# Expert tiles of a fused transformer kernel: the short second half of the down product in two passes instead of three

## The chip, the cores and the metric

One Trainium2 chip, one core. The metric is the device time of one execution in microseconds (us); lower is better.

## The reference

The reference is a network of twelve sublayers on x of 1024 rows by 256 features, held as two halves of 512 rows, in float32. Two of the sublayers, alike in weights, are a mixture of experts, with another attention between them. After a layer norm each row chooses 2 of 8 experts; each expert is a gated product with 176 inner features, and a shared expert of 352 inner features is added:

```python
g = silu(jnp.einsum('bsd,efd->bsef', x, Wg))
u = jnp.einsum('bsd,efd->bsef', x, Wu)
out_e = jnp.einsum('bsef,edf->bsed', g * u, Wd)
routed_out = jnp.einsum('bsed,bse->bsd', out_e, w_full)
return routed_out + shared_out
```

`Wg` and `Wu` are 8 x 176 x 256, `Wd` is 8 x 256 x 176. The result is added to x with factor 0.5.

## The kernel before

The kernel is written engine by engine: each engine has its own program, and the order is written out by hand, with semaphores between. x stays on chip for the whole run. The sublayers follow each other, and two halves of the rows (b = 0 and 1) alternate.

**Precision.** Every float32 operand of a product is split into a high part (type float32r) and a low part (the rest). A product takes three passes of TensorE, high x high, high x low and low x high (`mm3`, L283 to L285). `mm3c` strings several such triples over 128-row slices of the contraction, all into one accumulator in PSUM.

**The expert stage** (units 12/13 and 16/17, functions `pe_moe2`, `act_moe2`, `dve_moe2`, `pool_moe2`, `sp_moe2`). First come the router and the shared expert. The rows are then scattered into expert order in HBM, padded for each expert to tiles of 128 rows: 15 tiles for each half, 30 in a stage (`N2`), 60 in the kernel. The high and low parts of all experts' weights (`m_a` and `m_b`) lie on chip; the expert of a tile is known only at run time, so its weights are addressed through a register that PE loads (L927). For each expert the weights are 704 columns of gate and up, then two blocks of 256 columns of down: one for inner features 0 to 127, one for features 128 to 175, whose other 80 partitions are zero (`layout`, `a["ex2"]`).

**The tile loop** is a software pipeline. In iteration n PE does:
- `tile_x(n+1)`: two transposes of the gathered rows (L860)
- `tile_gu(n)`: gate and up, six passes of 352 columns (L283 to L285)
- `tile_h(n-1)`: two transposes of the inner activation `m_h` (L879); columns 176 to 255 of `m_h` are zero from a memset at the stage's start
- `tile_down(n-2)`: six passes of 256 columns (L283 to L285), three for each block of 128 inner features

ScalarE (ACT) makes the high part of the transposed rows (L973), silu of the gate (L979), the high part of the transposed activation (L985) and the copy of the result out of PSUM (L991). DVE makes the low part of the rows (`x_lo`, L1150), the product of silu and up (`h`, L1157) and the low part of the transposed activation (`h_lo`, L1164). SP loads gathered rows three to four tiles ahead and stores results. The transposed activations have two buffers each, `m_hTh` and `m_hTl`; these are parts of the tensors `xh` and `xl`, and the trace shows them under these names.

**Other work in the loop.** In the first stage, iterations 6 to 11 have a memset of 1536 columns on DVE (L1213). From iteration 19 on GpSimd (POOL) gathers results of the first half from HBM (L1245), and DVE adds them to x, two operations in each of four iterations (`dve_combine`, L1040), with statistics of the next layer norm after them.

Passes with other than 128 rows exist at other places: four transposes of 8 rows (L811) behind the router's product, the scores of the second attention with 48 rows (L1796), and 64-row products of the sparse weight's preparation (L2402).

Of the kernel before, what the change touches and what calls it, by code (L numbers as in the profile page):

```python
# [24 lines left out]
ALU = mybir.AluOpType  # L25
# [8 lines left out]
P = 128  # L34
NB = 2
T = 512
D = 256
TT = T // P
DC = D // P
# [12 lines left out]
FE, FS = 176, 352  # L52
CH0 = HID0 // P
SH_CH = -(-FS // P)
EW = 2 * DC * FE + 2 * D
NT = (2 * T + E * (P - 1)) // P
H = 16
# [54 lines left out]
def build(nc, a, out, stop=N_UNITS):  # L112

    with ExitStack() as ctx:
# [5 lines left out]
        def sem(name):  # L120
            if name in REUSED:
                name = REUSED[name][0]
            if name not in sems:
                sems[name] = ctx.enter_context(nc.semaphore(name))
            return sems[name]

        def since(name, count):

            return sem(name), REUSED.get(name, ('', 0))[1] + count
# [5 lines left out]
        ps = ctx.enter_context(nc.psum_tensor("ps", [P, 8, 512], F32))  # L135
# [40 lines left out]
        def f32(ap):  # L176
            return ap.bitcast(F32)
# [3 lines left out]
        def sublayer_tensors(**shapes):  # L181

            with ExitStack() as own:
                return [own.enter_context(nc.sbuf_tensor(name, shape, dt)) for name, (shape, dt) in shapes.items()]
# [8 lines left out]
        ex = small[:, 96:128].rearrange("p (i e) -> p i e", i=TT)  # L193
# [25 lines left out]
        (m_a, m_h, m_ts, m_y) = sublayer_tensors(  # L219
            m_a=([P, E * EW], F32R), m_h=([P, 2, D], F32), m_ts=([P, 2, FE], F32), m_y=([P, 2, D], F32))  # L220
        _a, m_hh, m_hl = sublayer_tensors(_m_a=([P, E * EW], F32R), m_hh=([P, 2, T], F32R), m_hl=([P, 2, T], F32R))
        _a, lgT_f = sublayer_tensors(_lg_a=([P, E * EW], F32R), lgT_f=([P, T], F32))
        lgT = lgT_f[0:E, :]
        _a, m_raw = sublayer_tensors(_m_pad=([P, 12000], F32), m_raw=([P, E * EW], F32))
        _a, m_b = sublayer_tensors(_m_pad2=([P, 12000], F32), m_b=([P, E * EW], F32R))
        _a, m_late = sublayer_tensors(_m_pad3=([P, 12000], F32), m_late=([P, 2 * TT, D], F32))
# [54 lines left out]
        def mm3(pe, o, l, r, start, stop):  # L281

            pe.matmul(o, l[0], r[0], start=start, stop=False, skip_group_check=True)  # L283
            pe.matmul(o, l[0], r[1], start=False, stop=False, skip_group_check=True)  # L284
            return pe.matmul(o, l[1], r[0], start=False, stop=stop, skip_group_check=True)  # L285

        def mm3c(pe, o, ls, rs):

            for c in range(len(ls)):
                last = mm3(pe, o, ls[c], rs[c], c == 0, c == len(ls) - 1)  # L290
            return last
# [8 lines left out]
        def acc(t):  # L300

            return ps[:, 6 + t // 2, (t % 2) * D:(t % 2 + 1) * D]
# [453 lines left out]
        def expert(t, e, rows=slice(0, P)):  # L756

            return t[rows, e * EW:(e + 1) * EW]

# [18 lines left out]
        def sw(j, at, n=P):  # L778

            k = j * (W_DOWN + D) + at  # L780
            if k < 2 * SLOT:
                return whf[:, k:k + n], wlf[:, k:k + n]
            return rch[:, k:k + n], rcl[:, k:k + n]
# [6 lines left out]
        def xt_full(t, n):  # L790
# [3 lines left out]
        m_hTh, m_hTl = [t[:, 1, :, :].rearrange("p c t -> p (c t)")[:, 2 * D:4 * D].rearrange("p (k n) -> p k n", k=2)  # L794
                        for t in (xh, xl)]

        def pe_moe2(pe, u):
# [30 lines left out]
            def gate(b, j):  # L828
                g = SH_CH * (2 * m + b) + j
                if g >= 2:  # L830
                    pe.wait_ge(*since("sh_silu", g - 1))
                mm3c(pe, ps[:, 2 + g % 2, :], [sw(j, W_GATE + c * P) for c in range(DC)], [xT(b, c) for c in range(DC)])\
                    .then_inc(sem("sh_gate"), 1)

            def up(b, j):
                g = SH_CH * (2 * m + b) + j
                if g >= 2:
                    pe.wait_ge(*since("sh_h", g - 1))
                mm3c(pe, ps[:, 4 + g % 2, :], [sw(j, W_UP + c * P) for c in range(DC)], [xT(b, c) for c in range(DC)])\
                    .then_inc(sem("sh_up"), 1)  # L840

            def down(b, j):
                g = SH_CH * (2 * m + b) + j
                if j == 0:
                    if b == 0:
                        units_done(pe, u)
                    else:
                        pe.wait_ge(*since("sh_res", TT * (2 * m + 1)))
                pe.wait_ge(*since("sh_lo", g + 1))
                for t in range(TT):  # L850
                    last = mm3(pe, acc(t), (m_hh[:, g % 2, t * P:(t + 1) * P], m_hl[:, g % 2, t * P:(t + 1) * P]),
                               sw(j, W_DOWN, D), j == 0 and t % 2 == 0, j == SH_CH - 1)
                last.then_inc(sem("sh_down"), 1)
# [28 lines left out]
            def tile_down(n, at):  # L882
                pe.wait_ge(*since("t_hlo", n + 1))
                if n < n0 + 2:
                    pe.wait_ge(*since("r2_pos", 2 * (m + 1)))
                else:
                    pe.wait_ge(*since("t_y", n - 1))
                mm3c(pe, ps[:, n % 2, 0:D],
                     [[t[:, n % 2, c * P:(c + 1) * P] for t in (m_hTh, m_hTl)] for c in range(2)],
                     [[t[:, bass.ds(at + (2 * DC * FE + c * D), D)] for t in (m_a, m_b)] for c in range(2)])\  # L890
                    .then_inc(sem("t_down"), 1)

            if m == 0:
                pe.wait_ge(sem("w_split"), RAW0["att2"] + 4)
# [26 lines left out]
            at = {}  # L921
# [7 lines left out]
            for n in range(n0 - 1, n0 + N2 + 2):  # L929
                if n + 1 < n0 + N2:  # L930
                    load(n + 1)
                    tile_x(n + 1)
                if n0 <= n < n0 + N2:
                    if n == n0:
                        pe.wait_ge(*since("m_blo", E * (m + 1)))
                    tile_gu(n, at[n])
                if n == n0 + N2 - 1:
                    pe.wait_ge(*since("t_xlo", n0 + N2))
                    pe_T(pe, u + 2)
                if n0 <= n - 1 < n0 + N2:  # L940
                    tile_h(n - 1)
                if m == 1 and n == n0 + N2 + 1:
                    pe_scale3(pe, 18)
                if n0 <= n - 2:
                    tile_down(n - 2, at.pop(n - 2))
            pe.wait_ge(*since("t_y", n0 + N2))

        def act_moe2(s, u):
# [9 lines left out]
            def chunk(b, j):  # L958
                g = SH_CH * (2 * m + b) + j
                s.wait_ge(*since("sh_gate", g + 1))  # L960
                if g >= 2:
                    s.wait_ge(*since("sh_lo", g - 1))
                s.activation(m_s[:, g % 2, :], ps[:, 2 + g % 2, :], ACT.Silu).then_inc(sem("sh_silu"), 1)
                s.wait_ge(*since("sh_h", g + 1))
                if g >= 2:
                    s.wait_ge(*since("sh_down", g - 1))
                s.activation(m_hh[:, g % 2, :], m_s[:, g % 2, :], ACT.Copy).then_inc(sem("sh_hi"), 1)
# [25 lines left out]
            def split(b, j):  # L993

                if m == 1 and SH_CH * b + j < 4:
                    for e in (0, 1):
# [50 lines left out]
        def dve_moe2(v, u):  # L1047
# [105 lines left out]
            def h(n):  # L1153
                v.wait_ge(*since("t_s", n + 1))
                if n >= 2:
                    v.wait_ge(*since("t_hT", n - 1))
                v.tensor_tensor(m_h[:, n % 2, 0:FE], m_ts[:, n % 2, :], ps[:, 4 + n % 2, FE:2 * FE], ALU.mult)\  # L1157
                    .then_inc(sem("t_h"), 1)

            def h_lo(n):  # L1160
                v.wait_ge(*since("t_hhi", n + 1))
                if n >= 2:
                    v.wait_ge(*since("t_down", n - 1))
                v.tensor_tensor(m_hTl[:, n % 2, :], ps[:, 6 + n % 2, 0:D], f32(m_hTh[:, n % 2, :]), ALU.subtract)\  # L1164
                    .then_inc(sem("t_hlo"), 1)

            dve_stats(v, u + 1)
            top(0)
# [1602 lines left out]
def layout(**t):  # L2771
# [25 lines left out]
    ex = np.zeros((E, P, EW), one)  # L2797
    gu = np.concatenate([f["L2_ffn_Wg"], f["L2_ffn_Wu"]], axis=1)
    ex[:, :, 0:2 * DC * FE] = gu.reshape(E, 2 * FE, DC, P).transpose(0, 3, 2, 1).reshape(E, P, 2 * DC * FE)
    wd = f["L2_ffn_Wd"].transpose(0, 2, 1)  # L2800
    ex[:, :, 2 * DC * FE:2 * DC * FE + D] = wd[:, 0:P]
    ex[:, 0:FE - P, 2 * DC * FE + D:] = wd[:, P:]
    a["ex2"] = ex
    a["moe2_consts"] = np.broadcast_to(np.concatenate([
        np.repeat(P * np.arange(4, dtype=one), E), np.repeat(np.arange(NT, dtype=one), E), np.ones(E, one)])[None], (P, 4 * E + NT * E + E))
# [79 lines left out]
```

## Time and profile before

| | us |
|---|---|
| median of 3 runs | 1246.28 |
| lowest, highest | 1245.73, 1247.02 |
| the profiled execution | 1253.06 |
| its span, first to last instruction | 1251.3 |
| mean granted clock of TensorE in it | 0.942 of full speed |

| engine | busy us | share |
|---|---|---|
| PE (passes) | 1097.6 | 88% |
| PEld (weight loads) | 941.7 | 75% |
| DVE | 845.9 | 68% |
| ACT | 616.0 | 49% |
| POOL | 556.7 | 44% |

Times of rows count from the first instruction. The two stretches of expert tiles lie from about 465 to 541 us and from about 780 to 854 us. A row of the timeline has the start, the duration, the engine, the line and the operation with the tiles it writes and reads, and in brackets the idle time before it and what ended it. Several equal instructions in a row are merged (x4), with the time from the first start to the last end. Passes of TensorE are pipelined: each lasts longer than the distance to the next one, so the rate is read from the starts. `48*128` is an operation with 48 rows and 128 columns of weights. A window's PEclk is the granted clock: 1.00 is 2.4 GHz, 0.50 is 1.2 GHz.

### The profile page before, as it was taken

What the parts mean: (1) busy time and instruction counts of PE and PEld (TensorE: products, weight loads), DVE (VectorE), ACT (ScalarE), POOL (GpSimd) and SP (SyncE); (2) the same over time, 40 slices, a digit from 0 to 9 for tenths busy, and PEclk for the clock granted to TensorE, in tenths of its full rate; (3) what the DMA queues carried; (4) which work ended last, traced back from release to release, by engine and by line L of the source; (5) the groups of instructions that cost most, each with busy time, mean ns of one, the idle gap of its engine ahead of it and who ended that gap; (6) DMA issues with size and microseconds to landing.
All of it is one profiled execution on the core that took longest, in us unless ns stands there. A gap on an engine that the chain in (4) does not pass through costs nothing.

```text
span 1251.3 us, 21657 instructions
## 1 busy us (share of the span) xinstructions
PE 1097.6 (88%) x6545; PEld 941.7 (75%) x6545; DVE 845.9 (68%) x2298; ACT 616.0 (49%) x1444; POOL 556.7 (44%) x664
## 2 busy tenths in 40 slices
PE   5887468999779989989979988996799998999996
PEld 4776357777667778867767766985699997899995
DVE  5577665778977857558867867555756565665666
ACT  2455734321112345557847864554555554555552
POOL 5476718742436450235524418423344443444430
PEclk9898869999889999989999997998899999999998
DMA  5125312230004023422521112343001010010101
GB/s 177 60 64 199 112 69 76 76 114 20 1 1 183 0 94 107 131 70 56 157 61 44 39 68 85 109 136 110 26 26 50 25 44 32 26 51 25 47 3 34
DMA packets 48466, 87.85 MB, mean 70 GB/s; under 512 B 9664, under 2 KB 28480, under 8 KB 47936
## 3 DMA queue, kind: packets, MB, share of 16 engines
q1 hardware_dynamic: 41248, 70.17, 17.8%
q0 software_dynamic: 5120, 13.83, 3.6%
q10 hardware_dynamic: 2016, 2.83, 0.7%
q8 instruction: 43, 0.70, 0.2%
q14 instruction: 39, 0.32, 0.1%
HBM read 61.24 MB, written 19.27 MB: 64 GB/s over the span
## 4 chain that ended last, share of the span: by engine, by line
PE 54%; DVE 17%; ACT 6%; issue 4%; POOL 3%; DMA 1%; SPq 0%; DVEq 0%; POOLq 0%; ACTq 0%
PE ps L283 16%; PE ps L285 15%; PE ps L284 15%; PE ps L1846 4%; DVE a_ptl L1870 3%; DVE a_p L1807 2%; ACT a_p L1815 2%; ACT a_pth L1862 2%; DVE x L1573 1%; PE ps L860 1%; PE ps L879 1%; DVE stats L329 1%; PE ps L419 1%; POOL raw L1245 1%; PE ps L1595 1%
## 5 line engine op out<-in xcount | busy, mean ns | idle before, releaser
L1833 POOL TENSOR_SCALAR a_p<-a_p,small 128x128 f32<-128x128 f32 (+3 forms) x256 | 132.7, 535 | 218.5 <-DVE small L1824 218.3
L1815 ACT ACTIVATE a_p<-a_p,small 128x128 f32<-128x128 f32 (+3 forms) x256 | 142.1, 557 | 78.5 <-DVE small L1807 76.2
L1870 DVE TENSOR_TENSOR a_ptl<-ps,a_pth 128x384 fp32r<-128x384 f32 (+1 forms) x192 | 106.7, 597 | 60.9 <-ACT a_pth L1862 60.5
L283 PE MATMUL ps<-xh,wh 128*128 128x512 f32 x304 | 127.1, 418 | 10.5 <-POOL wl L511 6.0
L284 PE MATMUL ps<-xl,wh 128*128 128x512 f32 x304 | 123.2, 405 | 0.0
L285 PE MATMUL ps<-xh,wl 128*128 128x512 f32 x304 | 122.8, 404 | 0.0
L1862 ACT ACTIVATE a_pth<-ps 128x384 fp32r<-128x384 f32 (+1 forms) x192 | 90.6, 525 | 58.3 <-PE ps L1846 58.1
L1807 DVE CUSTOM_DVE_ANT_0 a_p<-ps,maskrow 128x128 f32<-128x128 f32 (+3 forms) x256 | 112.0, 485 | 6.2 <-PE ps L285 3.3
L395 POOL TENSOR_TENSOR rstd<-veps,nhalf 128x4 f32<-128x4 f32 x24 | 26.0, 1085 | 184.1 <-DVE veps L339 184.1
L1846 PE MATMUL ps<-ident,a_p 128*128 128x128 f32 x640 | 86.0, 282 | 11.4 <-POOL a_p L1833 4.2
L480 POOL TENSOR_TENSOR wl<-raw,wh 128x256 fp32r<-128x256 f32 (+1 forms) x64 | 88.3, 1380 | 5.3
L283 PE MATMUL ps<-m_a,xh 128*128 x240 | 84.7, 353 | 4.4 <-DVE xl L1150 1.8
L1846 PEld LDWEIGHTS ps<-ident,a_p 128*128 128x128 f32 x640 | 72.9, 145 | 14.9 <-POOL a_p L1833 6.0
L478 POOL TENSOR_SCALAR wh<-raw 128x256 fp32r<-128x256 f32 (+1 forms) x64 | 45.7, 713 | 78.5 <-PE ps L285 78.2
L283 PEld LDWEIGHTS ps<-xh,wh 128*128 128x128 f32 x304 | 59.2, 195 | 26.2 <-POOL wl L511 7.8
L284 PE MATMUL ps<-m_b,xh 128*128 x240 | 73.9, 308 | 0.0
L285 PE MATMUL ps<-m_a,xl 128*128 x240 | 73.8, 307 | 0.0
L285 PEld LDWEIGHTS ps<-xh,wl 128*128 128x128 f32 x304 | 59.0, 194 | 14.6
L284 PEld LDWEIGHTS ps<-xl,wh 128*128 128x128 f32 x304 | 59.4, 195 | 11.0
L1573 DVE SCALAR_TENSOR_TENSOR x<-ps,small,x 128x256 f32<-128x256 f32 x128 | 61.8, 483 | 8.5 <-PE ps L285 2.2
L283 PE MATMUL ps<-drh,xh 128*128 (+2 forms) x160 | 61.0, 381 | 2.2 <-DVE x L1573 2.2
L285 PE MATMUL ps<-drh,xl 128*128 (+2 forms) x160 | 59.7, 373 | 0.0
(372 smaller groups left out, 3394.2 us busy)
## 6 DMA issues: line engine op xcount, KB each, us to landing
raw<-in_w SPq DMA_DIRECT2D x32, 384.0 KB
raw<-in_qk SPq DMA_DIRECT2D x16, 512.0 KB
raw<-moe_x SPq DMA_DIRECT2D x60, 128.0 KB
moe_y<-m_y SPq DMA_DIRECT2D x60, 128.0 KB
m_raw<-in_ex SPq DMA_DIRECT2D x8, 608.0 KB, 7.6
m_raw<-in_ex POOLq DMA_DIRECT2D x8, 608.0 KB, 4.2
raw<-in_v SPq DMA_DIRECT2D x16, 256.0 KB
moe_x<-drh SPq DMA_DIRECT2D x8, 480.0 KB
```

The lines of the kernel that those rows point to most:

```text
L283: pe.matmul(o, l[0], r[0], start=start, stop=False, skip_group_check=True)
L284: pe.matmul(o, l[0], r[1], start=False, stop=False, skip_group_check=True)
L285: return pe.matmul(o, l[1], r[0], start=False, stop=stop, skip_group_check=True)
L478: g.tensor_scalar(oh, raw[:, p, at:n], 1.0, 1.0, ALU.mult, ALU.mult).then_inc(sem("w_hi"), 1)
L480: g.tensor_tensor(ol, raw[:, p, at:n], f32(oh), ALU.subtract).then_inc(sem("w_split"), 1)
L1573: v.scalar_tensor_tensor(out=xt, in0=ps[:, 2 + t, e * D:(e + 1) * D], scalar=w_moe1[:, t, 2 * k + e:2 * k + e + 1], in1=xt, op0=ALU.mult, ...
L1807: v.tensor_tensor_reduce(p[:, par, P_AT[i]:P_AT[i + 1]], ps[:, bank, at:at + KEYS[i]], maskrow[:, T - KEYS[i]:T], 1.0, -NEG, ALU.add, ALU.min,
L1815: s.activation(p[:, par, P_AT[i]:P_AT[i + 1]], p[:, par, P_AT[i]:P_AT[i + 1]], ACT.Exp, bias=h_nmx[:, par, i:i + 1], scale=scale, accum_ou ...
L1833: g.tensor_scalar(pp, pp, h_inv[:, par, i:i + 1], 1.0, ALU.mult, ALU.mult).then_inc(sem("at_norm"), 1)
L1846: last = pe.transpose(ps[:, banks[f], at:at + P], p[:, par, P_AT[i] + kb * P:P_AT[i] + (kb + 1) * P], ident[:, :])
L1862: s.activation(dst, ps[:, bank, 0:cols], func, **how).then_inc(sem("at_fhi"), 1)
L1870: ins = v.tensor_tensor(dst, ps[:, bank, 0:cols], f32(hi), ALU.subtract)
```

## The change

The second block of the down product has only 48 inner features. The change puts them twice on the 128 partitions: at 0 to 47 and at 64 to 111.

- **Layout:** the 48 rows of `Wd` stand in the second block at partitions 0 and at 64 (`HF`). The block's size, and so every transfer, stays as it was.
- **`h`:** one operation of 176 columns becomes two: 128 columns, and the last 48 written twice (at columns 128 and 192 of `m_h`), through an input that repeats.
- **`h_lo`:** one operation of 256 columns becomes two: 128 columns into `m_hTl` as before, and for the second block only partitions 64 to 127, in place, in `m_hTh`. So the second block of `m_hTh` holds the high part above and the low part below.
- **`tile_down`:** three passes for the first block as before. For the second, one pass of 128 rows with `m_a` (high x high and low x high at once), and one of 64 rows with `m_b` (high x low).

```diff
--- before.py
+++ after.py
@@ -52,6 +52,7 @@
 FE, FS = 176, 352
 CH0 = HID0 // P
 SH_CH = -(-FS // P)
+HF = P // 2
 EW = 2 * DC * FE + 2 * D
 NT = (2 * T + E * (P - 1)) // P
 H = 16
@@ -885,10 +886,12 @@
                     pe.wait_ge(*since("r2_pos", 2 * (m + 1)))
                 else:
                     pe.wait_ge(*since("t_y", n - 1))
-                mm3c(pe, ps[:, n % 2, 0:D],
-                     [[t[:, n % 2, c * P:(c + 1) * P] for t in (m_hTh, m_hTl)] for c in range(2)],
-                     [[t[:, bass.ds(at + (2 * DC * FE + c * D), D)] for t in (m_a, m_b)] for c in range(2)])\
-                    .then_inc(sem("t_down"), 1)
+                o, tail = ps[:, n % 2, 0:D], m_hTh[:, n % 2, P:2 * P]
+                mm3(pe, o, [t[:, n % 2, 0:P] for t in (m_hTh, m_hTl)],
+                    [t[:, bass.ds(at + 2 * DC * FE, D)] for t in (m_a, m_b)], True, False)
+                pe.matmul(o, tail, m_a[:, bass.ds(at + (2 * DC * FE + D), D)], start=False, stop=False, skip_group_check=True)
+                pe.matmul(o, tail[0:HF], m_b[0:HF, bass.ds(at + (2 * DC * FE + D), D)], start=False, stop=True,
+                          skip_group_check=True).then_inc(sem("t_down"), 1)
 
             if m == 0:
                 pe.wait_ge(sem("w_split"), RAW0["att2"] + 4)
@@ -1154,15 +1157,22 @@
                 v.wait_ge(*since("t_s", n + 1))
                 if n >= 2:
                     v.wait_ge(*since("t_hT", n - 1))
-                v.tensor_tensor(m_h[:, n % 2, 0:FE], m_ts[:, n % 2, :], ps[:, 4 + n % 2, FE:2 * FE], ALU.mult)\
+                v.tensor_tensor(m_h[:, n % 2, 0:P], m_ts[:, n % 2, 0:P], ps[:, 4 + n % 2, FE:FE + P], ALU.mult)
+
+                def twice(t):
+                    return t.rearrange("p (o n) -> p o n", o=1).to_broadcast([P, 2, FE - P])
+
+                v.tensor_tensor(m_h[:, n % 2, P:2 * P].rearrange("p (o n) -> p o n", o=2)[:, :, 0:FE - P],
+                                twice(m_ts[:, n % 2, P:FE]), twice(ps[:, 4 + n % 2, FE + P:2 * FE]), ALU.mult)\
                     .then_inc(sem("t_h"), 1)
 
             def h_lo(n):
                 v.wait_ge(*since("t_hhi", n + 1))
                 if n >= 2:
                     v.wait_ge(*since("t_down", n - 1))
-                v.tensor_tensor(m_hTl[:, n % 2, :], ps[:, 6 + n % 2, 0:D], f32(m_hTh[:, n % 2, :]), ALU.subtract)\
-                    .then_inc(sem("t_hlo"), 1)
+                v.tensor_tensor(m_hTl[:, n % 2, 0:P], ps[:, 6 + n % 2, 0:P], f32(m_hTh[:, n % 2, 0:P]), ALU.subtract)
+                low = m_hTh[HF:P, n % 2, P:2 * P]
+                v.tensor_tensor(low, ps[HF:P, 6 + n % 2, P:2 * P], f32(low), ALU.subtract).then_inc(sem("t_hlo"), 1)
 
             dve_stats(v, u + 1)
             top(0)
@@ -2800,6 +2810,7 @@
     wd = f["L2_ffn_Wd"].transpose(0, 2, 1)
     ex[:, :, 2 * DC * FE:2 * DC * FE + D] = wd[:, 0:P]
     ex[:, 0:FE - P, 2 * DC * FE + D:] = wd[:, P:]
+    ex[:, HF:HF + FE - P, 2 * DC * FE + D:] = wd[:, P:]
     a["ex2"] = ex
     a["moe2_consts"] = np.broadcast_to(np.concatenate([
         np.repeat(P * np.arange(4, dtype=one), E), np.repeat(np.arange(NT, dtype=one), E), np.ones(E, one)])[None], (P, 4 * E + NT * E + E))
```

PE's instructions around the down product of one tile, before (L879 transposes of `m_h`, L860 transposes of the next raw tile):

```order
L879 MATMUL ps<-ident,m_h 128x128 x2
L283 ISA
L283 MATMUL ps<-m_a,xh 128x256
L284 REGISTER_ALU
L284 MATMUL ps<-m_b,xh 128x256
L285 MATMUL ps<-m_a,xl 128x256
L283 ISA
L283 MATMUL ps<-m_a,xh 128x256
L284 REGISTER_ALU
L284 MATMUL ps<-m_b,xh 128x256
L285 MATMUL ps<-m_a,xl 128x256
L927 TENSOR_LOAD m_tab
```

and in the change (lines from 283 on are one higher, later ones up to three; the size shown is the output's):

```order
L880 MATMUL ps<-ident,m_h 128x128 x2
L284 ISA
L284 MATMUL ps<-m_a,xh 128x256
L285 REGISTER_ALU
L285 MATMUL ps<-m_b,xh 128x256
L286 MATMUL ps<-m_a,xl 128x256
L892 ISA
L892 MATMUL ps<-m_a,xh 128x256
L893 REGISTER_ALU
L893 MATMUL ps<-m_b,xh 128x256
L930 TENSOR_LOAD m_tab
```

The third pass of the second block is gone, and its last pass (L893) stands directly before the next tile's load of the register and transposes.

DVE's instructions of a tile with a memset, before:

```order
L1213 MEMSET drh 128x1536
L1150 TENSOR_TENSOR xl<-ps,xh 128x256
L1157 TENSOR_TENSOR m_h<-m_ts,ps 128x176
L1164 TENSOR_TENSOR xl<-ps,xh 128x256
L1213 MEMSET drl 128x1536
```

and in the change:

```order
L1223 MEMSET drh 128x1536
L1153 TENSOR_TENSOR xl<-ps,xh 128x256
L1160 TENSOR_TENSOR m_h<-m_ts,ps 128x128
L1165 TENSOR_TENSOR m_h<-m_ts,ps 128x2x48
L1173 TENSOR_TENSOR xl<-ps,xh 128x128
L1175 TENSOR_TENSOR xh<-ps,xh 64x128
L1223 MEMSET drl 128x1536
```

Five operations stand where three stood; the order is the same.

## Rows read from the trace of the kernel before

**Rows 1.** The page, part 4: share of the last-ending chain by engine.
```profile
PE 54%; DVE 17%; ACT 6%; issue 4%; POOL 3%; DMA 1%; SPq 0%; DVEq 0%; POOLq 0%; ACTq 0%
```
**Rows 2.** Windows: stretch, us, busy us and count of PE, PEld, DVE, ACT, POOL, PEclk, DMA share, GB/s.
```profile
484.00:496.00 12.00, 11.80 (x84) 10.81 (x82) 10.66 (x20) 6.33 (x20) 0.00 (x0) 1.00 0.39 117
788.00:822.00 34.00, 34.00 (x245) 32.50 (x245) 17.86 (x49) 19.58 (x61) 7.90 (x6) 1.00 0.38 117
516.00:519.00 3.00, 3.00 (x14) 2.90 (x13) 2.15 (x7) 1.09 (x3) 2.08 (x4) 0.52 0.67 195
```
**Rows 3.** Timeline of PE, one ordinary expert tile (start us, us, engine, line).
```profile
501.69 0.38 PE L879 MATMUL ps<-ident,m_h 128*128 128x128 f32 x2
...
502.38 0.28 PE L284 MATMUL ps<-m_b,xh 128*128 x1
502.50 0.28 PE L285 MATMUL ps<-m_a,xl 128*128 x1
502.67 0.41 PE L860 MATMUL ps<-ident,raw 128*128 128x128 f32 x2
...
503.97 0.38 PE L879 MATMUL ps<-ident,m_h 128*128 128x128 f32 x2
```
**Rows 4.** Timeline of PE, four 8-row passes among 128-row ones.
```profile
433.76 0.40 PE L285 MATMUL ps<-xh,wl 128*128 128x512 f32 x1
434.08 0.41 PE L811 MATMUL ps<-ident,raw 8*128 8x8 f32 x4
434.43 0.50 PE L283 MATMUL ps<-xh,wh 128*128 128x512 f32 x1
434.76 0.40 PE L284 MATMUL ps<-xl,wh 128*128 128x512 f32 x1
435.00 0.39 PE L285 MATMUL ps<-xh,wl 128*128 128x512 f32 x1
```
**Rows 5.** Timeline of PEld, the same stretch.
```profile
434.42 0.19 PEld L283 LDWEIGHTS ps<-xh,wh 128*128 128x128 f32 x1
```
**Rows 6.** Timeline of PE, four 48-row passes between transposes and 128-row passes.
```profile
595.13 0.60 PE L1846 MATMUL ps<-ident,a_p 128*128 128x128 f32 x4
595.66 0.91 PE L1796 MATMUL ps<-a_sk,a_sq 48*128 48x128 f32 x4
596.50 0.50 PE L283 MATMUL ps<-a_pth,drh 128*128 128x512 f32 x1
596.83 0.40 PE L284 MATMUL ps<-a_ptl,drh 128*128 128x512 f32 x1
```
**Rows 7.** Timeline of PE, behind 64-row passes.
```profile
48.10 1.42 PE L2402 MATMUL ps<-d_small,d_atoms 64*128 64x8 f32 x6
49.45 0.58 PE L283 MATMUL ps<-wh,ffn_hh 128*128 128x256 f32 x1
49.83 0.41 PE L284 MATMUL ps<-wl,ffn_hh 128*128 128x256 f32 x1
50.05 0.41 PE L285 MATMUL ps<-wh,ffn_hl 128*128 128x256 f32 x1
```
**Rows 8.** Timeline of DVE, a tile with a memset.
```profile
482.27 1.34 DVE L1213 MEMSET drh<- 128x1536 f32 x1 [0.27 <-issue]
...
483.80 0.32 DVE L1157 TENSOR_TENSOR m_h<-m_ts,ps 128x176 f32<-128x176 f32 x1
484.04 0.42 DVE L1164 TENSOR_TENSOR xl<-ps,xh 128x256 fp32r<-128x256 f32 x1
484.73 1.34 DVE L1213 MEMSET drl<- 128x1536 f32 x1 [0.27 <-issue]
```
**Rows 9.** Timeline of DVE, h_lo of the tile of Rows 3.
```profile
502.53 0.42 DVE L1164 TENSOR_TENSOR xl<-ps,xh 128x256 fp32r<-128x256 f32 x1
```
**Rows 10.** Timeline of DVE, four 128-column operations in a row.
```profile
551.18 0.90 DVE L1996 TENSOR_TENSOR drl<-a_vf,drh 128x128 fp32r<-128x128 f32 x4
```
**Rows 11.** Timeline of DVE, a combine that waits for a gather.
```profile
521.02 0.48 DVE L1040 SCALAR_TENSOR_TENSOR x<-raw,small,x 128x256 f32<-128x256 f32 x1 [1.23 <-DMA raw<-moe_y,m_pos]
```

## The prediction

> **What bounds the kernel now.** I read the page first: TensorE (PE) holds 54% of the chain that ended last, VectorE (DVE) 17% [rows 1]. Then the windows inside the two stretches of expert tiles, which the change touches (some 72 us each, 30 tiles each). From 788 to 822 us PE is busy for all of 34.00 us at granted clock 1.00, DVE for 17.86 and ScalarE for 19.58 [rows 2]: there the tiles are bound by PE alone. Then one tile on PE's timeline [rows 3]: from one pair of transposes of `m_h` to the next is 503.97 - 501.69 = 2.28 us, and the passes of the down product begin 0.12 us apart (502.38, 502.50). The exception is six tiles of the first stretch that carry a memset of 1.34 us on DVE: memset to memset is 484.73 - 482.27 = 2.46 us [rows 8], and DVE is busy for 10.66 of 12 us [rows 2]. These are bound by DVE.
>
> **What the change removes.** One pass of 256 columns in each of 60 tiles, with its weight load. A pass takes PE 0.12 us [rows 3]. Taken alone that would be 60 x 0.12 = 7 us.
>
> **What it adds on PE.** The last of the five passes has 64 rows, with passes of 128 rows on both sides. The question is what a change of the row count costs. Rows of other stages tell it:
> - Into fewer rows: passes of 512 columns begin 0.24 us apart (434.76, 435.00), but the 8-row pass comes 434.08 - 433.76 = 0.32 us behind its forerunner [rows 4]: +0.08. For 48 rows, transposes begin (0.60 - 0.27)/3 = 0.11 us apart, with 0.27 as the length of the last, so the last of the four begins at 595.46, and the 48-row pass at 595.66 [rows 6]: +0.09.
> - Out again: the first 128-row pass is followed by the next only after 0.33 us instead of 0.24 (434.43 to 434.76) [rows 4]: +0.09. Its weight load began at 434.42, with the pass and not one pass ahead of it [rows 5], so it lies open. The same stands behind 48 rows (596.50 to 596.83) [rows 6].
> - Whole excursion, 8 rows: from 433.76 to 434.76 is 1.00 us; two passes of 0.24 and four small ones of 0.07 ((0.41 - 0.20)/3) make 0.76: +0.24. Whole excursion, 48 rows: 0.09 in; the four passes of 128, 256, 384 and 512 columns take 596.50 - 595.66 = 0.84 us, where 1280 columns at 0.24 per 512 are 0.60: +0.24; 0.09 behind: +0.42.
> - 64 rows show it only at half the clock: the first 128-row pass behind them takes 49.83 - 49.45 = 0.38 us, the next 0.22 [rows 7]: +0.16.
>
> For one 64-row pass I add: 0.09 in, 0.09 for its own load, which can't start ahead, 0.09 for the way out, 0.09 for the load of the transpose behind it: 0.36. Off goes 0.04, as the transposes already begin 0.17 us behind the down product and not 0.12 [rows 3]. Less the pass saved, 0.36 - 0.04 - 0.12 = **+0.20 us a tile**. Bounds: 0.24 - 0.12 - 0.04 = +0.08 (8-row excursion) and 0.42 - 0.12 = +0.30 (48-row excursion). I stay at 0.20, since 48 rows are nearest to 64, but that run has four passes and ours one. Times the 54 tiles that PE bounds: **+10.8 us** (4.3 to 16.2).
>
> The Trainium skill (TensorEngine Tiling (Array Packing), "Key Properties") says that changing the tiling mode drains TensorE. If the drain were all, only the 0.09 in and 0.09 out would be paid, and a tile would take 0.18 - 0.12 = 0.06 us more; rows 5 show that an open weight load comes on top.
>
> **What it adds on DVE.** `h` is two operations instead of one, of 128 and 96 columns, and `h_lo` two of 128 columns. Four operations of 128 columns take 0.90 us, with 0.285 for the last, so 0.205 us apart [rows 10]. `h` to `h_lo` was 0.24 and becomes 2 x 0.205 = 0.41; `h_lo` to the memset was 0.69 and becomes 0.205 + 0.69 - (0.42 - 0.285) = 0.76 [rows 8]. That is +0.24 a tile. No row shows an operation that starts at partition 64. If it overlaps neither neighbour (0.08 each, the difference of 0.285 and 0.205) and the memset's neighbour loses its overlap too (1.34 - 1.25), it is up to +0.48. I take 0.32, one overlap lost.
> - In the six memset tiles this is the bound: 2.46 + 0.32 = 2.78 us against 2.28 + 0.20 on PE. 6 x 0.32 = **+1.9 us** (1.4 to 2.9).
> - In ordinary tiles it is hidden: DVE is busy half the time [rows 2], and `h_lo` ends at 502.95 [rows 9], 1 us ahead of the transposes at 503.97 behind which its product stands [rows 3]. `h_lo` would end some 0.35 us later. Without that cover it would cost 0.32 in each tile. In the tiles with combines (two operations of 0.5 us) DVE and PE come to about the same.
>
> The Trainium skill (VectorE: DVE Perf Modes, "Two Vector instructions with no wait between them") holds an operation whose input starts in another quadrant until all earlier ones have finished; by it the memset tiles would be at the upper end, +2.9 us.
>
> **What hides some of it.** In a combine DVE waits up to 1.23 us for a gathered row [rows 11]; a slower tile lets the gather land in time. Two or three such waits of this size or less in both stretches: **-1.3 us** (0 to 2.2). No weights, no DMA sizes and no semaphore waits change: the weight row block is loaded at full height before and after.
>
> **Sum.** 10.8 + 1.9 - 1.3 = +11.4, rounded to +11.5 us. The profiled execution took 1253.06 us (span 1251.3), 6.8 us or 0.5% above the median of 1246.28, so its like would be 1264.6, and the median **1257.8 us**. What a measurement can tell from no change is about 0.2%, 2.5 us.
>
> **Rivals.**
> - The row count costs nothing beside other work, and the pass saved is real. For it: the pass has the same columns and its load the same length. Against it: rows 4 to 7, every change of rows in the trace shows the cost. Time: some 46 tiles, without those of memset or combine, x -0.12 = -5.5, +1.9 for memsets, +0.5 for combines: -3.1, 1243.2 us. It decides when both changes together cost less than 0.12 us. By the Trainium skill (TensorE: Matmul & The Clock Gate, "LDWEIGHTS (loading the stationary operand)") the load goes by columns, the rows don't matter; that would lead here. Chance 0.12.
> - The changes of rows cost just what the pass gives (0.12 to 0.16, since part of the drain lies in the 0.05 that the transposes lag anyway, and the 64-row load is pulled ahead). Only the 0.6 of DVE net of waits stays: 1246.9 us. Chance 0.06.
> - The clock falls. With memset tiles of 2.78 us PE idles for some 0.3 us in each. At the lower level (granted clock 0.52) 14 passes start in 3 us, 4.7 per us, against 245 in 34, 7.2 per us [rows 2], so a stretch of the six tiles (17 us) at 1.2 GHz would make a tile of 2.48 us one of 3.8: +1.0 x 6 = +6 on top, 1263.8 us. Against it: the same tiles ran at 2.46 with PE waiting now and the clock stayed 1.00. Chance 0.08.
> - The forecast as summed: 0.74.
>
> **Numbers.** The forecast's own range is 1246.28 + 4.3 + 1.4 - 1.3 = 1250.7 to 1246.28 + 16.2 + 2.9 = 1265.4. The range of 8 in 10 reaches down to 1249 and up to 1266; left out is the first rival, the second, and the tip of the third. Faster by over 0.2%: 0.12. Within 0.2%: 0.05. Slower: 0.83.
>
> **What would show it.** On PE: five passes, 60 fewer; the transposes of the raw tile (L861) start about 0.3 us behind the 64-row pass and its load starts with it; an ordinary tile takes 2.4 to 2.5 us. On DVE: memset to memset 2.7 to 2.9 us. Wrong would be ordinary tiles of 2.1 to 2.2 us (first rival), a clock below 1.00 through the memsets (third), or PE idle in ordinary tiles with DVE as the releaser.

## The result and the profile after

| | us |
|---|---|
| kernel after, median of 4 runs | 1258.3 (1255.55 to 1261.29) |
| kernel before, 4 runs on the same chip | 1246.01 (1241.36 to 1247.02) |
| ratio after / before | 1.0113 (95%: 1.0089 to 1.0136) |
| profiled execution after, its span | 1255.55, 1253.7 |

The change makes the kernel slower by 1.1%, 14 us by the ratio (11 to 17), 12.3 by the medians. The page of the profile of the kernel after, busy time by engine and the chain that ended last:

```profile
PE 1097.8 (88%) x6485; PEld 931.8 (74%) x6485; DVE 864.1 (69%) x2418; ACT 618.5 (49%) x1444; POOL 556.5 (44%) x664
...
PE 54%; DVE 18%; ACT 6%; issue 3%; POOL 2%; DMA 1%; SPq 1%; DVEq 0%; POOLq 0%; ACTq 0%
```

60 passes are gone, and yet PE is busy as long as before; DVE has 120 more operations and 18.2 us more work. The chain's shares answer to [rows 1]: one point went to DVE.

An ordinary tile on PE's timeline (answers to [rows 3]; L893 is the 64-row pass, L861 the transposes of the next raw tile, L880 those of `m_h`):

```profile
500.97 0.38 PE L880 MATMUL ps<-ident,m_h 128*128 128x128 f32 x2
...
501.43 0.28 PE L286 MATMUL ps<-m_a,xl 128*128 x1
501.54 0.28 PE L892 MATMUL ps<-m_a,xh 128*128 x1
501.75 0.38 PE L893 MATMUL ps<-m_b,xh 64*128 x1
502.06 0.44 PE L861 MATMUL ps<-ident,raw 128*128 128x128 f32 x2
502.25 0.41 PE L284 MATMUL ps<-m_a,xh 128*128 x1
...
503.31 0.27 PE L880 MATMUL ps<-ident,m_h 128*128 128x128 f32 x1
```

The tile takes 503.31 - 500.97 = 2.34 us; ten tiles of the second stretch have a mean of 2.35, before 2.235. The starts tell where: the last 128-row pass is followed after 0.21 us instead of 0.12 (+0.09), the 64-row pass after 0.31 (0.12, the distance of two full passes, and +0.19). Its load and the next, on PEld (answers to [rows 5]):

```profile
501.75 0.18 PEld L893 LDWEIGHTS ps<-m_b,xh 64*128 64x128 f32 x1
502.06 0.20 PEld L861 LDWEIGHTS ps<-ident,raw 128*128 128x128 f32 x2
```

Both loads begin with their passes: they lie open. From the transposes to the next pass it is 502.25 - 502.06 = 0.19 us. In the kernel before, the pass behind the transposes at 502.67 [rows 3] is this one, 0.23 us later:

```profile
502.90 0.42 PE L283 MATMUL ps<-m_a,xh 128*128 x1
```

But the tile of rows 3 is one of the longer ones. Ordinary tiles of the kernel before take anything from 2.11 to 2.37 us. One of 2.13 (480.74 - 478.61):

```profile
478.61 0.38 PE L879 MATMUL ps<-ident,m_h 128*128 128x128 f32 x2
...
479.43 0.28 PE L285 MATMUL ps<-m_a,xl 128*128 x1
479.55 0.38 PE L860 MATMUL ps<-ident,raw 128*128 128x128 f32 x2
479.69 0.41 PE L283 MATMUL ps<-m_a,xh 128*128 x1
...
480.74 0.38 PE L879 MATMUL ps<-ident,m_h 128*128 128x128 f32 x2
```

Here the transposes follow at once (0.12) and the next pass 0.14 us behind them. Beside this tile the transposes of the change cost 0.05 more (0.19 against 0.14; the pair takes 0.44 instead of 0.38). The change's ordinary tiles hardly vary: nearly all take 2.35 us.

A tile with a memset on DVE (answers to [rows 8]):

```profile
479.46 1.34 DVE L1223 MEMSET drh<- 128x1536 f32 x1 [0.38 <-issue]
480.83 0.42 DVE L1153 TENSOR_TENSOR xl<-ps,xh 128x256 fp32r<-128x256 f32 x1
481.17 0.28 DVE L1160 TENSOR_TENSOR m_h<-m_ts,ps 128x128 f32<-128x128 f32 x1
481.37 0.25 DVE L1165 TENSOR_TENSOR m_h<-m_ts,ps 128x96 f32<-128x96 f32 x1
481.53 0.28 DVE L1173 TENSOR_TENSOR xl<-ps,xh 128x128 fp32r<-128x128 f32 x1
481.82 0.29 DVE L1175 TENSOR_TENSOR xh<-ps,xh 64x128 fp32r<-64x128 f32 x1
482.50 1.34 DVE L1223 MEMSET drl<- 128x1536 f32 x1 [0.38 <-issue]
```

3.04 us instead of 2.46. The memset now sits 0.38 us behind its forerunner and not 0.27, the first half of `h_lo` is followed after 0.29 and not 0.20, and the operation behind the memset no longer overlaps it.

Two further places differ. In the second stretch a combine waits longer for its gathered row, PE stands still behind it, and the clock falls to its lower level. DVE and PE of the kernel after, then its windows (columns as in [rows 2]):

```profile
836.84 0.48 DVE L1043 SCALAR_TENSOR_TENSOR x<-raw,small,x 128x256 f32<-128x256 f32 x1 [1.56 <-DMA raw<-moe_y,m_pos]
```
```profile
838.10 0.43 PE L284 MATMUL ps<-m_a,xh 128*128 x1 [1.46 <-DVE xl L1153]
```
```profile
836.00:838.00 2.00, 0.64 (x3) 0.27 (x3) 0.94 (x3) 0.75 (x2) 0.00 (x0) 1.00 0.32 108
838.00:840.00 2.00, 1.90 (x9) 1.84 (x10) 1.67 (x6) 0.28 (x1) 0.00 (x0) 0.70 0.26 66
840.00:842.00 2.00, 2.00 (x9) 1.55 (x9) 1.46 (x5) 0.80 (x3) 0.00 (x0) 0.50 0.00 0
```

And between the first stretch and the scores of the second attention a transfer lands later, so that PE waits; in the kernel after, and below it before:

```profile
549.55 0.91 PE L1806 MATMUL ps<-a_sk,a_sq 48*128 48x128 f32 x4 [2.44 <-DMA a_sk<-a_kh]
```
```profile
551.67 0.90 PE L1796 MATMUL ps<-a_sk,a_sq 48*128 48x128 f32 x4 [1.20 <-DMA a_sk<-a_kh]
```

Stretches of the profiled executions, us, read from PE's timeline: the tiles from the first to the last transposes of `m_h`, the way from these to the first scores, and from the last of the second stretch to PE's last pass. `after_again` is a second profile of the same kernel, from the experiments below.

| | first tiles | to the scores | second tiles | end |
|---|---|---|---|---|
| before | 68.6 | 13.2 | 66.9 | 395.4 |
| after | 71.7 | 17.5 | 71.6 | 395.2 |
| after_again | 72.5 | 15.2 | 71.2 | 395.1 |

The 68.6 holds the window at granted clock 0.52 [rows 2]; the same kernel with its memsets spread (`before_spread`) has 65.0, of which the shorter memset tiles explain 1.3. So the lower level also came inside the tiles before the change, in the first stretch; in `after` it came in the second. The 17.5 holds 7 us at the lower clock that `after_again` does not have.

### The profile page after: what moved, and what is told of

Same layout as the page of the kernel before. It is cut to its first block, busy times and chain, and to the rows that moved or that the text cites. A ratio compares the mean times of both kernels' runs of the same rounds, so it can differ in the third digit from the quotient of the medians.

```text
span 1253.7 us, 21657 instructions
## 1 busy us (share of the span) xinstructions
PE 1097.8 (88%) x6485; PEld 931.8 (74%) x6485; DVE 864.1 (69%) x2418; ACT 618.5 (49%) x1444; POOL 556.5 (44%) x664
## 4 chain that ended last, share of the span: by engine, by line
PE 54%; DVE 18%; ACT 6%; issue 3%; POOL 2%; DMA 1%; SPq 1%; DVEq 0%; POOLq 0%; ACTq 0%
PE ps L284 16%; PE ps L285 14%; PE ps L286 14%; PE ps L1856 3%; DVE a_ptl L1880 3%; DVE a_p L1817 2%; ACT a_p L1825 2%; ACT a_pth L1872 1%; PE ps L861 1%; DVE x L1583 1%; PE ps L893 1%; DVE stats L330 1%; PE ps L1605 1%; PE ps L880 1%; PE ps L420 1%
## 5 line engine op out<-in xcount | busy, mean ns | idle before, releaser
L284 PE MATMUL ps<-m_a,xh 128*128 x180 | 67.5, 375 | 6.8 <-DVE xl L1153 4.6
L285 PEld LDWEIGHTS ps<-xl,wh 128*128 128x128 f32 x304 | 58.6, 193 | 10.7
L285 PE MATMUL ps<-drl,xh 128*128 (+2 forms) x160 | 59.7, 373 | 0.0
L284 PE MATMUL ps<-a_pth,drh 128*128 128x512 f32 (+3 forms) x128 | 47.1, 368 | 13.9 <-DVE a_ptl L1880 13.7
```

## The experiments

All medians are compared with runs of the kernel before on the same chip. "Tile" is the mean of ten ordinary tiles of the second stretch, "memset tile" the time from memset to memset.

| kernel | ratio (95%) | tile | memset tile |
|---|---|---|---|
| before | | 2.235 | 2.46 |
| after_again | 1.012 (1.0102 to 1.0137) | 2.35 | 3.05 |
| rows128 | 1.0078 (1.005 to 1.0106) | 2.19 | 3.05 |
| six_last64 | 1.0086 (1.0061 to 1.0111) | 2.47 | 2.47 |
| six_three64 | 1.0082 (1.0059 to 1.0105) | 2.46 | 2.46 |
| six_dve4 | 1.001 (0.999 to 1.0029) | 2.24 | 2.59 |
| six_dve4_at64 | 1.0046 (1.0031 to 1.006) | 2.23 | 3.00 |
| after_spread | 1.0107 (1.0077 to 1.0136) | 2.35 | 2.35 |
| before_spread | 0.9999 (0.9977 to 1.0021) | 2.24 | 2.24 |
| rows128_spread | 1.0025 (1.0014 to 1.0036) | 2.19 | 2.1 to 2.3 |
| mixed | 1.0015 (0.9997 to 1.0033) | 2.09 | 2.58 |
| mixed_spread | 1.0008 (0.9989 to 1.0027) | 2.16 | 2.2 |
| mixed2_spread | 1.0011 (0.9996 to 1.0025) | 2.15 | 2.0 to 2.3 |

**Five passes, all of 128 rows.** The change, but its last pass takes the whole block, so it adds the product of the two low halves.

```
-                pe.matmul(o, tail[0:HF], m_b[0:HF, bass.ds(at + (2 * DC * FE + D), D)], start=False, stop=True,
+                pe.matmul(o, tail, m_b[:, bass.ds(at + (2 * DC * FE + D), D)], start=False, stop=True,
```

> The change with its last pass at 128 rows instead of 64 (it adds low x low, nothing is left out). Theory 1, the change of the row count costs PE about 0.23 us a tile (0.35 of the change's tile, less the pass saved): ordinary tiles go from 2.35 us to 2.12, memset tiles stay at 3.04; 54 x -0.12 + 6 x 0.58 against before, -3 us, about 1243 us. Rival, DVE's longer chain sets the ordinary tiles: they stay at 2.35 us and the time at 1258.

Two tiles on PE's timeline:

```profile
496.49 0.28 PE L893 MATMUL ps<-m_b,xh 128*128 x1
496.63 0.41 PE L861 MATMUL ps<-ident,raw 128*128 128x128 f32 x2
496.85 0.42 PE L284 MATMUL ps<-m_a,xh 128*128 x1
...
498.62 0.28 PE L893 MATMUL ps<-m_b,xh 128*128 x1
498.86 0.41 PE L861 MATMUL ps<-ident,raw 128*128 128x128 f32 x2
```

The tile is 2.19 us, only 0.05 under the six passes: the transposes follow the last pass after 0.14 us in one tile and 0.24 in the next. So the row change costs 2.35 - 2.19 = 0.16 us beside five full passes, and the pass saved is worth 0.05 in this kernel's mean, not 0.12. (`mixed` below has the same five full passes and means of 2.09 and more, with single tiles of 1.99.) The kernel still lost 0.8%, 9.7 us, to before, with faster ordinary tiles: that is not the row change. The time is neither that of theory 1 nor that of the rival.

**The row change without the saving.** The kernel before with its six passes, the last one on rows 0 to 63, or the last three (the rows left out hold zeros).

```
...
+                pe.matmul(o, m_hTl[0:64, n % 2, P:2 * P], m_a[0:64, bass.ds(at + (2 * DC * FE + D), D)], start=False, stop=True,
```

> The kernel before with six passes, the last of them at 64 rows (its other rows hold zeros in the weights). DVE as before. Theory 1: two changes of the row count without the saving, ordinary tiles 2.24 + 0.23 = 2.47 us, 54 x 0.23 = +12.4 us, 1258 us. Rival, rows cost nothing: 2.24 us a tile, 1246 us.

> The kernel before with all three passes of the second block at 64 rows. Theory 1, the price is paid at the change, not in each pass: as the run with one such pass, plus up to 0.05 us for each pass inside (48-row passes begin 0.17 us apart, 128-row ones 0.12): 2.47 to 2.57 us a tile, +12 to +18 us, 1258 to 1264 us. Rival, the price is paid by each 64-row pass: 3 x 0.23 = 0.69 us a tile, 1283 us.

One tile of the first on PE's timeline:

```profile
490.55 0.28 PE L891 MATMUL ps<-m_a,xh 128*128 x1
490.67 0.28 PE L893 MATMUL ps<-m_b,xh 128*128 x1
490.88 0.38 PE L895 MATMUL ps<-m_a,xl 64*128 x1
491.19 0.44 PE L860 MATMUL ps<-ident,raw 128*128 128x128 f32 x2
491.38 0.41 PE L283 MATMUL ps<-m_a,xh 128*128 x1
```

The same two gaps, 0.21 and 0.31, and the same pair of transposes of 0.44. Both kernels have tiles 0.23 us longer in the mean, whether one pass has 64 rows or three in a row: the price is paid at the change of rows, not per pass, and DVE's operations are those of before. Nearly every tile takes 2.47 us in the first kernel and 2.46 in the second; beside the tile of 2.13 the excursion costs 0.34.

Over the tiles that is 54 x 0.23 = 12.4 us; the ratio says 10.7. In the memset tiles the excursion is hidden: they stay at 2.47, bound by DVE. The waits of the combines are hidden too. The five distances of each stretch in which they lie (the 19th to the 23rd) take 12.33 and 12.33 us here, just five times 2.47. In `before_spread` and `six_dve4`, two kernels with six full passes, they hold 1.6 and 2.1 us more than ten tiles of 2.24. Taken off, that makes the 12.4 us 10.3 to 10.8.

**Only the count of DVE's operations, then their start.** The kernel before with `h` and `h_lo` in two operations each, once all from partition 0, once with the 48 features on partitions 64 to 111 (and the second weight block's rows with them). PE's six passes stay.

```
-                v.tensor_tensor(m_hTl[:, n % 2, :], ps[:, 6 + n % 2, 0:D], f32(m_hTh[:, n % 2, :]), ALU.subtract)\
+                v.tensor_tensor(m_hTl[:, n % 2, 0:P], ps[:, 6 + n % 2, 0:P], f32(m_hTh[:, n % 2, 0:P]), ALU.subtract)
+                v.tensor_tensor(m_hTl[:, n % 2, P:2 * P], ps[:, 6 + n % 2, P:2 * P], f32(m_hTh[:, n % 2, P:2 * P]), ALU.subtract)\
...
+                v.tensor_tensor(m_hTl[64:P, n % 2, P:2 * P], ps[64:P, 6 + n % 2, P:2 * P], f32(m_hTh[64:P, n % 2, P:2 * P]), ALU.subtract)\
```

> The kernel before with h in two operations (128 and 48 columns) and h_lo in two (128 columns each), all from partition 0. PE as before, ordinary tiles 2.24 us. Theory 2, the start at partition 64 makes most of the 0.58 us of a memset tile: here only the count counts, 2.46 + 0.12 + 0.07 = 2.65 us a memset tile, +1.1 us, 1247 us. Rival, the count of operations makes it all: 3.04 us a memset tile, +3.5 us, 1249.5 us.

> As six_dve4 (six passes of 128 rows, four DVE operations), but the 48 inner features stand at partitions 64 to 111, so the second h_lo starts at partition 64. Theory 2, the start at partition 64 makes most of a memset tile's growth: about 3.0 us instead of the 2.6 of six_dve4. Rival, the repeated input of h or the in-place write of the change made it: 2.6 us. Ordinary tiles 2.24 us by both; time 1243 to 1246 us.

DVE's timeline, a memset tile of the first and then of the second:

```profile
483.88 1.34 DVE L1215 MEMSET drh<- 128x1536 f32 x1 [0.27 <-issue]
485.13 0.36 DVE L1150 TENSOR_TENSOR xl<-ps,xh 128x256 fp32r<-128x256 f32 x1
...
485.72 0.28 DVE L1165 TENSOR_TENSOR xl<-ps,xh 128x128 fp32r<-128x128 f32 x1
485.92 0.28 DVE L1166 TENSOR_TENSOR xl<-ps,xh 128x128 fp32r<-128x128 f32 x1
486.47 1.34 DVE L1215 MEMSET drl<- 128x1536 f32 x1 [0.27 <-issue]
```
```profile
483.19 1.34 DVE L1215 MEMSET drh<- 128x1536 f32 x1 [0.38 <-issue]
484.56 0.42 DVE L1150 TENSOR_TENSOR xl<-ps,xh 128x256 fp32r<-128x256 f32 x1
...
485.21 0.28 DVE L1165 TENSOR_TENSOR xl<-ps,xh 128x128 fp32r<-128x128 f32 x1
485.51 0.29 DVE L1166 TENSOR_TENSOR xl<-ps,xh 64x128 fp32r<-64x128 f32 x1
486.19 1.34 DVE L1215 MEMSET drl<- 128x1536 f32 x1 [0.38 <-issue]
```

Two more operations make 486.47 - 483.88 = 2.59 us (+0.13), the start at partition 64 makes 3.00 (+0.41 more), in these pieces: 0.30 instead of 0.20 before the operation that starts there, 0.68 instead of 0.55 behind it, 1.37 instead of 1.25 from the memset to its follower, and the remaining 0.06 between that one and `h`. The Trainium skill (VectorE: DVE Perf Modes, "Two Vector instructions with no wait between them") has such an operation wait until the earlier ones have finished; the first piece agrees, 0.10 us: the operation begins 0.30 us behind one that lasts 0.28. The memset's follower, too, now begins only after the memset's end (1.37 us, where that lasts 1.34). So the start costs three times what the count does. In the whole kernel the two differ by 0.36% (1.0046 against 1.001), 4.5 us, of which six tiles explain 6 x 0.41 = 2.5; the intervals, some 2 us to each side for both, allow the rest to be noise.

**Memsets cut in halves over 12 tiles**, in the change, in the kernel before and with five full passes. It takes away the tiles that DVE bounds.

```
-                if m == 0 and 6 <= n - n0 < 12:
+                if m == 0 and 6 <= n - n0 < 18:
...
-            s.wait_ge(sem("a2_vzero"), 6)
+            s.wait_ge(sem("a2_vzero"), 12)
```

> The change with the six memsets of 1536 columns made twelve of 768 in twelve tiles (6 to 17 of the first stretch). Theory 2, the six memset tiles are bound by DVE at 3.04 us: a half memset costs about 0.7 us less, so all twelve tiles fall to PE's 2.35 to 2.4 us, 6 x -0.65 = -3.9 us against the change, about 1254 us. Rival, these tiles cost nothing over the whole kernel (later waits swallow it): 1258 us.

> The kernel before with the memsets spread in the same way. The memset tiles go from 2.46 us to 2.24: 6 x -0.22 = -1.3 us, about 1245 us; rival, no change, 1246 us.

> Five passes of 128 rows and the memsets spread over twelve tiles. All tiles about 2.19 us, 60 x -0.05 - 6 x 0.2 = -4 us. Theory 3, the time at the lower clock stays up as in rows128, giving 4 us back: ratio 1.000. Rival, the memset tiles were all of the loss of rows128: ratio 0.997.

The memset tiles are gone in each (2.35, 2.24, some 2.2 us). For the kernel before no gain can be told (0.9999; the 1.3 us expected lie within the interval). With five full passes it takes the ratio from 1.0078 to 1.0025, 6.6 us, where six tiles explain 6 x (3.05 - 2.2) = 5.1: the memset tiles were most of what that kernel lost. What is left, 1.0025, was not expected either way (1.000 or 0.997). For the change itself only 1.012 or 1.0113 to 1.0107, within the intervals, although its first stretch is 69.0 instead of 71.7 or 72.5 us and its second, 69.2, has no fall of the clock. Six tiles should give 6 x (3.04 - 2.35) = 4.1 us; the ratio shows 1 to 2. Its profile lost some of it elsewhere, where its code is that of the change: at the end, 399.1 us instead of 395.2, with 31 us at the lower clock instead of 22, and in the second attention, 182.8 us from the first scores to the last product instead of 179.8 (31 us at the lower clock instead of 20). `rows128_spread` has 182.7 there, and also 31.

**The change once more**, beside the last three.

> The change once more, for the place of the time that the tiles don't explain. Theory 3, TensorE spends more time at the lower clock: mean granted clock 0.945 against 0.948 of before, and in the profile 3 us or more outside the tile stretches at the lower clock; the ratio again 1.011. Rival, the gap between 6 us from the tiles and 12 measured was the small number of runs: 1.006.

1.012, and the same wait of a combine in the second stretch (1.68 us on DVE, then 1.59 on PE), with the clock at 0.50 behind it. It is no accident of one execution. Theory 3 did not hold: the profile has 128 us at the lower clock in all, that of the kernel before 145, `before_spread` 114; and the granted clocks of the runs overlap, 0.942 to 0.949 against 0.941 to 0.953. Nor did the rival: the ratio stayed.

**High and low weight halves in one block.** To have five passes without any change of rows, the second down block of `m_a` holds the high half on partitions 0 to 63 and the low half below, so both last products run over 128 rows of one block, and `h_lo` is one operation again. The weight's split then needs a second operation.

```
+            low = m_a[HF:P, a1:a2]
+            eng.wait_ge(*since("m_blo", 2 * (E * m + e) + 1))
+            eng.tensor_tensor(low, m_raw[HF:P, a1:a2], f32(low), ALU.subtract).then_inc(sem("m_blo"), 1)
...
+                for i, t in enumerate((m_hTh, m_hTl)):
+                    last = pe.matmul(o, t[:, n % 2, P:2 * P], m_a[:, bass.ds(at + (2 * DC * FE + D), D)], start=False,
```

> Five passes of 128 rows with a mixed weight block: the second down block of each expert holds high parts on partitions 0 to 63 and low parts on 64 to 127, made once for each expert (16 small operations in the kernel), so h_lo is one operation again; h stays two. Nothing is left out. Ordinary tiles 2.12 us, memset tiles 2.46 + 0.12 = 2.6 us: 54 x -0.12 + 6 x 0.12 = -5.8 us against before, 1240.5 us. Rival, the ordinary tile can't fall below some other bound of 2.24 us, or the split of the weights delays the stages: 1246 us.

> The mixed weight block and the spread memsets together. All tiles at 2.12 to 2.15 us: 60 x -0.12 - 6 x 0.22 = -8.5 us against before, about 1238 us. Rival as in the run before: 1245 us.

> As mixed_spread, but in the second expert stage DVE splits each expert's weights in two operations without a wait between them. The stretch from the second attention's end to the second tiles, 4.3 us longer in mixed, goes back by 3 us or more: ratio 0.998. Rival, the second operation itself costs it: ratio 1.001 as before.

`mixed2_spread` has the waits of the split only in the first layer's weights. All three lie about 1% under the change's ratio, and none can be told from the kernel before. So the gains of 5.8 and 8.5 us expected did not come. The tiles do give. Where the transposes follow at once, one takes 791.34 - 789.35 = 1.99 us, 0.12 less than the shortest tiles of the kernel before (2.11), which is the pass saved:

```profile
789.35 0.38 PE L886 MATMUL ps<-ident,m_h 128*128 128x128 f32 x2
...
791.34 0.38 PE L886 MATMUL ps<-ident,m_h 128*128 128x128 f32 x2
```

Others take up to 2.3 us, so the mean depends on the tiles that are taken (2.09 to 2.19 in `mixed`). The stretches are 65.5 and 62.3 us (63.7 and 62.6, 63.2 and 62.5 for the other two). But the head of the second stretch takes 53.6 or 53.7 us in all three instead of 49.3. DVE's groups and PE's waits there, for `mixed`:

```profile
L779 DVE TENSOR_TENSOR m_b<-m_raw,m_a 128x960 fp32r<-128x960 f32 x8 | 9.2, 1154 | 0.2
L782 DVE TENSOR_TENSOR m_a<-m_raw,m_a 64x256 fp32r<-64x256 f32 x8 | 3.4, 422 | 0.3
```
```profile
PE ps L284 <- DVE m_hl L1136: 6.9, 1, 6.9
```

The split stands ahead of `m_hl` in DVE's order, and PE waits 6.9 us for that, where it waited 3.5 before. The wait between the operations is not it, since `mixed2_spread` lost as much without it; that leaves the second operation. How it makes 4.3 us is shown in part only: on DVE the split takes 9.2 + 3.4 = 12.6 us, where one operation for each expert took 10.8. Another 1.2 to 1.4 us is lost at the end (396.6 to 396.8 us, 26 us of it at the lower clock, 21 before).

## Why the prediction came out as it did

The forecast was 1257.8, the runs say 1258.3. The direction and the mechanism held: a change of rows costs PE more than the pass it saves, and the memset tiles pay on DVE. But two of the terms were off by about two, in opposite directions, one had the wrong sign as far as can be told, and two places were left out. That they add up is partly luck.

- **PE's term was too large: +0.20 us a tile forecast, +0.11 measured, 6 instead of 10.8 us.** The gross price was near: 0.36 forecast. Beside a tile of the kernel before whose transposes follow at once (2.13 us), `six_last64` takes 2.47, +0.34: 0.09 in, 0.19 out, 0.05 at the transposes. The pass saved is worth its 0.12 too, between such tiles (2.11 to 2.13, and 1.99 to 2.02 in `mixed`). The step that failed is "Off goes 0.04, as the transposes already begin 0.17 us behind the down product and not 0.12". The ordinary tiles of the kernel before stand 0.11 us above 2.13 in the mean, not 0.04, and with the excursion this spread is gone (all 2.35, or all 2.47): 0.34 - 0.12 - 0.11 = 0.11. The tile of rows 3 shows both parts of it, the transposes 0.05 late and the next pass 0.09 later behind them; only the first was taken off. With five full passes the spread stays: in `rows128` it leaves 0.05 of the pass's 0.12. What makes it is not shown.
- **DVE's term was too small: +0.32 us a memset tile forecast, +0.58 measured, 3.5 instead of 1.9 us**, beyond my upper bound of 0.48. The count was overrated (+0.24 forecast, +0.13 in `six_dve4`), the start at partition 64 underrated: 0.08 for one overlap lost, where it makes 0.41 through four gaps. The rule of the Trainium skill cited in the prediction gave the upper end, +2.9 us, and was the nearer one; it, too, came out below what was measured.
- **Hidden waits: -1.3 us forecast, not there in the change.** DVE's combines waited 2.0 us in all in the profile before (1.2 in the first stretch, 0.7 in the second), 1.6 in `after` (all in the second) and 2.6 in `after_again` (0.9 and 1.7). That a slower tile lets the gather land in time is right by itself: in `six_last64` the combines cost PE nothing. In the change, where DVE's own work has grown too, their ten distances hold 2.9 us (`after`) and 4.1 us (`after_again`) above ordinary tiles. That is 0.8 to 2.5 us more than in `before_spread` and `six_dve4`, but 2.4 to 3.6 less than in the profile before, with its 6.5. In the second stretch the third rival came in part: the clock did fall, yet at a combine and not at a memset, for 3.4 us. With 9 passes started in 2 us where a full window has 14, this is worth about (14 - 9)/14 x 3.4 = 1.2 us. It is no cost of the change alone, as the profile before has the same fall in its first stretch [rows 2].
- **Not in the forecast: the last tiles of each stretch.** The last two distances take 3.43 + 1.10 us in the change, 3.06 + 0.95 before: no next tile covers what DVE has more to do there (the first of the two is 3.38 in `six_dve4_at64` as well, and 3.16 in `six_last64`). That is 0.5 us a stretch, 0.3 of it beyond the 0.11 a tile; 0.6 us in both.
- **Not in the forecast: the way to the second attention's scores**, +2.0 us (15.2 against 13.2 in `after_again`). 0.3 of it come before the attention's first product, probably from DVE's added operations again. The rest is the later `a_sk` transfer. PE's wait for it is 1.1 to 1.25 us in the profiles of all nine kernels with six passes or with `mixed`'s split, and 1.9 to 2.9 in all five that have the change's `h_lo`, on five passes. In the trace one issue on SyncE's queue there takes 1.59 us instead of 0.59 (1.20 in `rows128_spread`). Its cause is not shown. `six_dve4_at64` does not have it, so the start at partition 64 alone is not the cause, and `rows128` has it, so the 64-row pass is not either.
- **The sum.** 6.0 for ordinary tiles, 3.5 for memset tiles, 0.6 for the last tiles, 2.0 on the way to the scores, and 0.8 to 2.5 for the combines and the clock behind them, as measured from `before_spread` and `six_dve4`: 12.9 to 14.6 us, against 14 (11 to 17) by the ratio and 14.8 by that of `after_again`. The parts come from single profiles, and the term of the combines changes its sign with the profile it is compared with, so one or two us of agreement are chance.
- **Rivals.** "Rows cost nothing" is excluded by `six_last64`, "the costs cancel" by tiles of 2.35 us in both stretches.

What stays open: why full-height tiles vary; why the issue takes longer; whether `after_spread` really gained less than its tiles (the intervals allow both); and why the end, or the second attention, took 1 to 4 us more in the profiles of several variants whose code there is that of before, always with 4 to 10 us more at the lower clock.

## What to carry to other kernels

A pass with fewer rows between full ones is no cheap pass: ask what the two changes of rows cost, since its weight load and the next lie open, and the price is the same for one such pass as for three. Cost a removed operation by what its neighbours do when it is gone, not by its distance to the next alone. Before adding a price to a tile, look at several tiles: where they vary, the shortest one tells the price, and the mean tells how much of it the gaps already there take up. An operation that starts at another partition pays on both sides and delays what follows, so a packing that lets the operands start at partition 0 is worth more than one that saves an instruction, and where it moves work to a split that PE waits for, the gain goes there.

## What the runs showed of the hardware

- A memset of 128x1536 is started 0.27 us behind operations of 128 partitions, but 0.38 behind one on partitions 64 to 127, in every kernel that has that operation (`after`, `rows128`, `six_dve4_at64`) and in none other; and its follower then begins 1.37 instead of 1.25 us after it.
- With passes of full height only, tiles alike in work vary: 2.11 to 2.37 us with six passes, 1.99 to 2.3 with five, as the transposes begin 0.12 to some 0.3 us behind the last pass, with no wait that the profile names. With 64-row passes among them the tiles hardly vary, 2.35, 2.46 or 2.47 us.
- Waits of PE of 1.46 and 1.59 us in a stretch at full clock were followed by some 3.4 us at the lower level in both profiles of the change. The length of the wait does not decide it alone: waits of 1.60 us in `rows128` and 1.49 in `mixed`, at a combine of the first stretch, were not followed by a fall (granted clock 1.00 from 514 to 526 us), and in the kernel before the clock fell at 516.1 us behind one of 0.90. The memset tiles' waits of 0.57 to 0.64 us in `rows128` and 0.43 to 0.45 in the change were not followed by one either.

```profile
516.72 0.42 PE L284 MATMUL ps<-m_a,xh 128*128 x1 [1.60 <-DVE xl L1153]
```
